# Second attention: the causal mask added to the scores in PSUM by VectorE, and row maxima turned ahead of planned searches

### Which function is being tuned?

```python
x = x + 0.5 * _L0_ffn_ref(_layernorm(x), ...)
x = x + _L0_attn_ref(_layernorm(x), ...)             # first attention, not causal
x = x + 0.5 * _L0_ffn_ref(_layernorm(x), ...)
x = x + 0.5 * _L1_ffn_ref(_layernorm(x), ...)
x = x + _L1_attn_ref(_layernorm(x), ...)             # second attention, causal
x = x + 0.5 * _L1_ffn_ref(_layernorm(x), ...)

def _L1_attn_ref(x, W_kv, g_kv, W_kdec, W_vdec, W_q, W_qdec, W_krope, W_qrope, W_o):
    ...
    q = jnp.concatenate([q_content, q_rope], axis=-1)     # 8 + 32 dimensions for each head
    k = jnp.concatenate([k_content, k_rope], axis=-1)
    scores = jnp.einsum('bhqd,bhkd->bhqk', q, k) * scale
    causal = jnp.tril(jnp.ones((Tx, Tx), dtype=bool))
    scores = jnp.where(causal[None, None], scores, -jnp.inf)
    attn = jax.nn.softmax(scores, axis=-1)
    out = jnp.einsum('bhqk,bhkd->bhqd', attn, v)
    return out.transpose(0, 2, 1, 3).reshape(Bx, Tx, -1) @ W_o
```

### What does the change do?

In units on the diagonal TensorE leaves out the mask product. VectorE waits for the scores, adds the same mask to the 128 x 128 square in PSUM in place, and signals `scores_masked`, for which ScalarE's exponential waits now. VectorE's searches and masks follow the order that the plan gives. The plan counts 240 ns of VectorE for a mask in place of 64 ns of TensorE. Within a gap between two units, a turn of the maxima is issued where the plan put it among the finds (`turn_at`), and no longer behind all of them; this part and a one-element exponential at the start of ScalarE's program hold for both attentions.

```diff
@@ -915,11 +915,16 @@
                 i, kt = groups[n]
                 return (i % 2 + 1) * BANK - group_start(i % 2, kt)
 
+            def diagonals(n):
+                i, kt = groups[n]
+                return a.causal and kt * P >= (i % 2) * BANK
+
             def plan():
 
 
 
-                early, valued, late, turned = [], [], [], []
+
+                early, valued, late, turned, turn_at = [], [], [], [], []
                 now = act = dve = 0.0
                 free_at = [0.0] * SCORE_BANKS
                 exp_at, found_at, arrived, copied = {}, {}, {}, {-1: 0.0}
@@ -978,9 +983,11 @@
                         w = group_width(u // HG)
                         paired = a.strips == 2 and last == "F" and when <= now
                         now = when + (10 if paired else cost + (5 + 0.417 * max(w, 64)) * chunks)
+                        scored = now + 210
                         if diagonals(u // HG):
-                            now += 64
-                        act = max(act, now + 210) + 0.8 * w + 70
+                            dve = max(dve, scored) + 240
+                            scored = dve + 100
+                        act = max(act, scored) + 0.8 * w + 70
                         exp_at[u] = act + 120
                         free_at[(u + k) % SCORE_BANKS] = act + 60
                         if owed is not None:
@@ -999,6 +1006,7 @@
                         act = max(act, now + 210) + 260
                         free_at[(u + k) % SCORE_BANKS] = act + 60
                         arrived[k] = act + 5500
+                        turn_at.append(f)
                         k += 1
                     else:
                         if v == (valued[-1] if valued else 0):
@@ -1014,16 +1022,17 @@
                 valued.append(v)
                 late.append(f)
                 turned.append(k)
-                return early, valued, late, turned
-
-            def diagonals(n):
-                i, kt = groups[n]
-                return a.causal and kt * P >= (i % 2) * BANK
-
-            early, valued, late, turned = plan()
+                return early, valued, late, turned, turn_at
+
+            early, valued, late, turned, turn_at = plan()
             assert late[-1] == len(pieces) and valued[-1] == len(groups) and turned[-1] == NB
             turn_gap = [next(u for u, x in enumerate(turned) if x > i) for i in range(NB)]
             whole_gap = [next(u for u, x in enumerate(valued) if x >= first_group[i + 1]) for i in range(NB)]
+
+            diagonal_units = [u for u in range(UNITS) if diagonals(u // HG)]
+
+            def masks_before(u):
+                return sum(x < u for x in diagonal_units)
 
             def score_slot(u):
                 return u + turned[u]
@@ -1064,6 +1073,7 @@
                 find_ready = sem(ph + "find_ready")
                 found = sem(ph + "found")
                 mask_set = sem(ph + "mask_set")
+                scores_masked = sem(ph + "scores_masked")
                 negated = sem(ph + "negated")
                 rm_chain = sem(ph + "rm_chain")
                 rm_split = sem(ph + "rm_split")
@@ -1073,6 +1083,7 @@
                 exp_done = sem(ph + "exp_done")
                 pv_done = sem(ph + "pv_done")
                 out_copied = sem(ph + "out_copied")
+                warmed = sem(ph + "warmed")
                 out_stored = [sem(ph + f"out_stored{s}") for s in range(SLOTS)]
                 pieces_of = [[(c, x, strip, *run) for x in range(2) for run in stretches([p[x] for p in products], a.longest)
                               for strip in range(a.strips)] for c, products in enumerate(a.products)]
@@ -1242,9 +1253,6 @@
                                                         operand(ke, s, c, j, r, kt * P, (kt + 1) * P),
                                                         operand(qe, s, c, j, r, c0, c1),
                                                         start=(c == 0), stop=(c == chunks - 1))
-                                if c == 0 and diagonals(n):
-                                    nc.tensor.matmul(big[:, score_bank(slot), c0 - half * BANK:c0 - half * BANK + P],
-                                                     ident_bf[:], mask_kq[:], start=False, stop=False)
                             last.then_inc(scores_ready, 1)
 
                         def pv(n):
@@ -1269,12 +1277,13 @@
                             while v < valued[u]:
                                 pv(v)
                                 v += 1
-                            while f < late[u]:
-                                find(f)
-                                f += 1
-                            while k < turned[u]:
-                                turn_rowmax(k)
-                                k += 1
+                            while f < late[u] or k < turned[u]:
+                                if k < turned[u] and f >= turn_at[k]:
+                                    turn_rowmax(k)
+                                    k += 1
+                                else:
+                                    find(f)
+                                    f += 1
                             if u == 0:
                                 pe.wait_ge(ones_in, 16 * SLOTS * a.strips)
                             if u < UNITS:
@@ -1284,22 +1293,39 @@
                     def _(dve):
                         if a.causal:
                             dve.wait_ge(mask_set, 2)
-                        for i in range(NB):
+                        def search(i, n):
                             x = i % 2
-
-                            wait(dve, rm_split, i - 1)
-                            for n, (j, t, w) in enumerate(finds[x]):
-                                dve.wait_ge(find_ready, find_no(i, n) + 1)
-                                src = big[:, find_bank(i, n):find_bank(i, n) + 2, :].rearrange("p a n -> p (a n)")
-                                at = j * CT + t
-                                if not a.causal:
-                                    nc.vector.tensor_reduce(rowmax[:, x, at:at + 1], src[:, 0:w], AX.X, ALU.max,
-                                                            negate=True).then_inc(found, FOUND)
-                                    continue
-                                wait(dve, found, (find_no(i, n) - FIND_SLOTS + 1) * FOUND)
-                                nc.vector.tensor_tensor_reduce(masked_scores[:, find_no(i, n) % FIND_SLOTS, 0:w], src[:, 0:w], unmasked[:, S - w:S], 1.0, NEG,
-                                                               ALU.add, ALU.max,
-                                                               maxes[:, x, at:at + 1]).then_inc(found, FOUND)
+                            j, t, w = finds[x][n]
+                            if n == 0:
+                                wait(dve, rm_split, i - 1)
+                            dve.wait_ge(find_ready, find_no(i, n) + 1)
+                            src = big[:, find_bank(i, n):find_bank(i, n) + 2, :].rearrange("p a n -> p (a n)")
+                            at = j * CT + t
+                            if not a.causal:
+                                nc.vector.tensor_reduce(rowmax[:, x, at:at + 1], src[:, 0:w], AX.X, ALU.max,
+                                                        negate=True).then_inc(found, FOUND)
+                                return
+                            wait(dve, found, (find_no(i, n) - FIND_SLOTS + 1) * FOUND)
+                            nc.vector.tensor_tensor_reduce(masked_scores[:, find_no(i, n) % FIND_SLOTS, 0:w], src[:, 0:w],
+                                                           unmasked[:, S - w:S], 1.0, NEG, ALU.add, ALU.max,
+                                                           maxes[:, x, at:at + 1]).then_inc(found, FOUND)
+
+                        def mask(u):
+
+                            i, kt = groups[u // HG]
+                            c0 = group_start(i % 2, kt) - (i % 2) * BANK
+                            dve.wait_ge(scores_ready, score_slot(u) + 1)
+                            tile = big[:, score_bank(score_slot(u)), c0:c0 + P]
+                            nc.vector.tensor_tensor(tile, tile, mask_kq[:], ALU.add).then_inc(scores_masked, 1)
+
+                        f = 0
+                        for u in range(UNITS):
+                            for i, n, half in pieces[f:late[u]]:
+                                if (half + 1) * BANK >= finds[i % 2][n][2]:
+                                    search(i, n)
+                            f = late[u]
+                            if diagonals(u // HG):
+                                mask(u)
 
                     @block.scalar
                     def _(act):
@@ -1315,6 +1341,9 @@
                             nc.scalar.copy(rm_turned[:, i % 2, :],
                                            big[0:3 * NFIND, score_bank(slot), 0:P // 2].bitcast(BF16)).then_inc(exp_done, 1)
 
+                        act.wait_ge(started, 1)
```

(7 more changed lines are left out.)

### Where does the old version spend its time?

The page is one execution under the profiler, slowest core; times in us unless marked ns, Lnnn a source line. Parts: engine busy times, 40 slices in busy tenths (PEclk is TensorE's granted clock), DMA queues, the critical chain, the costliest instruction groups (busy, mean ns, idle before and its releaser), DMA issues. The chain is left out here.

```text
span 2378.8 us, 32621 instructions
## 1 busy us (share of the span) xinstructions
PE 1856.6 (78%) x10773; PEld 811.3 (34%) x10773; DVE 1635.0 (69%) x2675; ACT 1313.5 (55%) x2675; POOL 434.8 (18%) x559
## 2 busy tenths in 40 slices
PE   1673749999999999668475577773689999999974
PEld 0452302222222222136354452321234444444423
DVE  5885658999999999231797249994366666666613
ACT  1452517888888888624442524551346656566532
POOL 1002520000000000050000239992000000000002
PEclk9776959999999999969677568885889999999977
DMA  1000320101010100110000104444424333343121
GB/s 48 1 1 25 66 68 20 30 20 31 19 32 19 33 19 19 27 34 0 1 0 1 33 20 156 153 156 129 127 68 122 109 116 97 114 119 110 55 48 36
DMA packets 80716, 135.85 MB, mean 57 GB/s; under 512 B 16313, under 2 KB 65359, under 8 KB 72865
## 3 DMA queue, kind: packets, MB, share of 16 engines
q1 hardware_dynamic: 77900, 132.82, 19.4%
q10 hardware_dynamic: 2656, 1.05, 0.2%
HBM read 88.44 MB, written 45.38 MB: 56 GB/s over the span
## 5 line engine op out<-in xcount | busy, mean ns | idle before, releaser
L1336 ACT ACTIVATE p_probs<-banks 128x512 f32<-128x512 f32 (+3 forms) x1792 | 875.3, 554 | 321.2 <-PE banks L1241 309.7
L1241 PE MATMUL banks<-p_q,p_k 51*128 51x512 bf16 (+8 forms) x2560 | 709.6, 353 | 34.2 <-issue 18.9
L1296 DVE TENSOR_REDUCE p_rowmax<-banks 128x1 f32<-128x1024 f32 x512 | 602.3, 1220 | 55.6 <-PE banks L1217 41.9
L1217 PE MATMUL banks<-p_k,p_q 48*128 48x512 bf16 (+4 forms) x1792 | 527.4, 370 | 80.1 <-DMA p_k<-first_k_parts 30.7
L1300 DVE CUSTOM_DVE_ANT_0 p_masked_scores<-banks,p_unmasked 128x896 f32<-128x896 f32 (+7 forms) x512 | 381.1, 757 | 259.2 <-issue 205.5
L1259 PE MATMUL banks<-p_probs,p_v 128*32 128x512 f32 (+3 forms) x3584 | 433.1, 560 | 6.2 <-ACT p_outs L1309 5.4
L1241 PEld LDWEIGHTS banks<-p_q,p_k 51*128 51x128 bf16 (+2 forms) x2560 | 231.8, 97 | 524.2 <-ACT p_probs L1336 332.6
L1217 PEld LDWEIGHTS banks<-p_k,p_q 48*128 48x128 bf16 (+1 forms) x1792 | 130.1, 97 | 235.4 <-DVE p_rowmax L1296 70.8
L709 DVE TENSOR_TENSOR p_parts<-p_rest,p_parts 128x512 bf16<-128x512 f32 x96 | 134.5, 1401 | 21.6 <-ACT p_parts L729 19.3
L257 POOL TENSOR_TENSOR rstd<-var_eps,minus_half 128x8 f32<-128x8 f32 x28 | 45.9, 1639 | 539.5 <-DVE var_eps L235 539.5
L738 POOL TENSOR_TENSOR p_whole<-p_rot 128x512 f32<-128x512 f32 x80 | 128.2, 1603 | 68.3 <-DVE p_rot L703 38.4
(11 more groups left out here) (192 smaller groups left out, 2018.7 us busy)
## 6 DMA issues: line engine op xcount, KB each, us to landing
p_q<-second_q_parts SPq DMA_DIRECT2D x96, 320.0 KB
p_k<-second_k_parts SPq DMA_DIRECT2D x96, 320.0 KB
second_k_parts<-p_parts SPq DMA_DIRECT2D x32, 384.0 KB, 2.5
second_q_parts<-p_parts SPq DMA_DIRECT2D x32, 384.0 KB, 2.5
attention_out<-p_outs SPq DMA_DIRECT2D x256, 18.0 KB
p_k<-first_k_parts SPq DMA_DIRECT2D x64, 64.0 KB
p_o_t<-attention_out SPq DMA_DIRECT2D x32, 128.0 KB
first_k_parts<-p_parts SPq DMA_DIRECT2D x32, 96.0 KB, 1.9
```

Of the source, the lines that this page charges most:

```text
L1217: last = nc.tensor.matmul(big[:, find_bank(i, n) + half, 0:w], operand(qe, s, 0, j, r, q0, q0 + P), operand(ke, s, 0, j, r, c0, c0 + w), s ...
L1241: last = nc.tensor.matmul(big[:, score_bank(slot), c0 - half * BANK:BANK], operand(ke, s, c, j, r, kt * P, (kt + 1) * P), operand(qe, s, c ...
L1296: nc.vector.tensor_reduce(rowmax[:, x, at:at + 1], src[:, 0:w], AX.X, ALU.max, negate=True).then_inc(found, FOUND)
L1336: nc.scalar.activation(probs[:, n % PROBS, heads[u % HG], c0:BANK], big[:, score_bank(slot), c0:BANK], ACT.Exp, scale=scale).then_inc(exp_ ...
```

### How long did it take before?

| | |
|---|---|
| time, median of 3 runs | 2384.68 us (2384.66 to 2386.48) |
| profiled execution, its own time | 2380.96 us |
| its span | 2378.8 us |
| granted TensorE clock, mean | 0.874 |
| busy: TensorE, VectorE, ScalarE, GpSimd | 1856.6, 1635.0, 1313.5, 434.8 us |
| mask products (L1246) | 512, 111.2 us busy, mean 221 ns |
| searches of the second attention (L1300) | 512, 381.1 us busy, mean 757 ns |

### What did the forecast say?

The prediction took TensorE to fill the second attention's time. From 2384.7 us it took 33 us (31 for mask products, 2 for turns) and added 45 us of waits for VectorE: 2397 us, range 2358 to 2424 us.

### Faster or slower?

Change in run time: +3.0%.

The changed kernel took 2455.87 us (median of 4 runs, 2449.04 to 2460.41) where the kernel before took 2384.67 us: ratio 1.0297, interval 1.0267 to 1.0328. It is 71 us slower. The forecast was 2397 us, in a range of 2358 to 2424 us. In the trace of the kernel before, the exponentials of the second attention run from 1658.7 to 2289.4 us of the span, somewhat wider than the 1700 to 2275 us given above.

What follows compares the result with a forecast made beforehand.

Steps and rivals of the forecast that it cites:

- TensorE sets the pace where the change acts: Second attention: TensorE fills the time, 98.77 of 100 us busy; dropping 512 mask products gains 31 us if it alone sets pace.
- The addition takes 292 ns: VectorE, second attention: each 128x128 mask addition from PSUM takes 292 ns, 148 us for all 512.
- VectorE goes to 90% busy: In the rows' 550 us, about 464 additions, 135 us, take VectorE from about 65% to about 90% busy.
- The seven searches counted against a diagonal: Beside an odd half's diagonal, 1911.2 to 1923.4 us: seven searches plus sixteen additions make 12.7 us of VectorE work in 12.2.
- A mask waits behind a search, and the exponential and the bank with it: Diagonal units: in-order VectorE delays an addition up to 1.2 us behind a search; exponential and score bank wait, then TensorE.
- 31 us off TensorE against 45 us of waits, 14 us net: Second attention: 512 mask products at 0.06 us save 31 us; 32 half passes waiting about 1.4 us for VectorE cost 45.
- One or two us from the turns and the table: Turning the maxima earlier and loading the exponential's table early gain one or two us, an estimate; 2 in the sum.
- The planner can move searches to tiles without a diagonal: VectorE's queue: some searches, not all, can move off the diagonals; no size of its own in the sum.

### Why the direction was right and the size was wrong

The changed kernel took 2455.9 us against 2384.7 us, where 2397 us was forecast. That it is slower was forecast, but most of the loss has a cause that the forecast did not have. The main cause of the loss is a collision of transfers that the prediction did not look for: with one wait added in SyncE's queue, that keeps the loads of later operands out of the DRAM round trip of the row maxima, the changed kernel took 2393.2 us, 63 us less. The kernel before, with three of those loads moved into the round trip and no other edit, took 2422.2 us against the 2386.6 us measured beside it, 36 us more.

The chain is this. The plan of the order was given a new price for a mask, 240 ns of VectorE in place of 64 ns of TensorE, and put value products earlier. The output of a half pass was complete some 6 us earlier, counted from the first exponential of the next one. SyncE, which stores it and then issues loads in its own order, issued them just as the maxima of the next half pass went out. Then 1.34 MB moved beside the maxima's 12 KB store and 12 KB load, where it had been 0.07 MB; the round trip took 9.5 us in place of 5.7 us; TensorE stood still for 2.5 us before the first score of each odd half pass; and in nine of eleven pairs it then ran at half clock, for 3.4 us in five of them and longer in four (these figures are from eleven pairs in the middle of the attention). A pair of half passes took 43.9 us in place of 37.5 us.

Point by point:

- *TensorE sets the pace where the change acts.* Right: with the loads held and the mask on TensorE it is busy 449 of 450 us at full clock (443 in the kernel before). With the mask on VectorE it is busy 424 of 450 us even with the loads held: it then waits for others.
- *The addition takes 292 ns.* Right: 295 ns. *VectorE goes to 90% busy.* Wrong: 77% with the loads held (346 of 450 us), 69% in the changed kernel (312 of 450 us). The step added whole recorded durations to a busy share, but records overlap: two additions in a row cover 0.49 us, and one begins as the search's read-out does. By busy time per pair (29.9 us with the loads held, 24.1 us before, 32 additions), an addition adds 0.18 us. The seven searches counted against a diagonal lie 2 us later than it; the diagonal's own 12.5 us (1909.0 to 1921.5 us by its exponentials) hold 7.8 us of searches, which with sixteen additions comes to the same full load.
- *A mask waits behind a search, and the exponential and the bank with it.* Right in kind: scores to exponential went from 0.13 to 1.09 us. But letting the mask pass the last search cut the wait before it from 0.63 to 0.23 us and left the time at 2455.4 us, where TensorE still stood 1.5 us before the first score of an odd half (2.5 us without that edit).
- *31 us off TensorE against 45 us of waits, 14 us net.* Mis-sized: measured with the loads held, the mask on VectorE costs 26.7 us net (2393.2 against 2366.4 us). The gain was sized rightly: in the eleven pairs the starts of a unit's two score products of 512 columns lie 0.278 us apart with a mask product between them (the kernel before) and 0.220 us without one (loads held, mask on VectorE), and the difference is 0.06 us for the narrower ones too, some 30 us for 512. So the waits are what was too small: about 56 us in place of 45, an estimate from 26.7 and 30.
- *One or two us from the turns and the table.* Mis-sized: 17.5 us (2369.0 against 2386.6 us). By the first exponentials of the second attention, 7 us are there at its first half pass, 13 us at its fourth, 18 us at its end. A turn that no longer stands behind finds shortens the start of an attention, when each next half pass waits for its maxima; this reading is argued. The table can give little of it: each load takes 1.28 us, and one in each attention moved out of the way of the first exponential.
- *The planner can move searches to tiles without a diagonal.* That was all that was said of the new order, and the sum had no term for what else it does. This unspoken step failed, and it is the one that mattered: a term put at nothing measured 63 us. The order was treated as a matter of TensorE, VectorE and ScalarE; it also sets when output is complete, and by SyncE's queue when transfers start. With the mask back on TensorE and the new order kept, the kernel still took 2443.3 us.

Without the collision the changed kernel took 2393.2 us, close to the 2397 us forecast. That is partly luck: a gain of 17.5 us where 2 were put, and a price of the mask of 26.7 us where 14 were, miss in opposite directions.

The sum by runs, each a difference of medians: new order and turns, loads out of the way and mask on TensorE, -20.1 us; mask to VectorE, +26.7 us; collision, +62.7 us; together +69.3 us, against +71.2 us measured. The kernel before itself read 2383.6 to 2386.6 us from one series of runs to the next, which is the size of what is left over. Taken the other way round (collision with the mask on TensorE) the collision is 76.9 us and the mask 12.6 us, probably because part of the mask's cost hides in the wait for the maxima.

With the mask on TensorE, the new order and 512 additions on VectorE that nothing waits for, the kernel took 2439.9 us, against 2443.3 us without them. So they cost nothing, but in an order that has the collision: TensorE's idle time before the first score of an odd half fell from 2.57 to 0.51 us. How the 26.7 us divide into VectorE's occupancy and the longer way to the exponential is open. An addition by GpSimd to the scores in place was not tried.

On the DMA side the Trainium skill has a rule that bears on this. Its page "DMA: Bandwidth & Descriptors", section "Issuing engines are not separate DMA queues", says that transfers started by different engines run on the same 16 DMA engines and interleave. The trace agrees: the maxima were issued by ScalarE and the loads by SyncE, and the 12 KB load of the maxima took 4.33 us to its last packet in place of 1.88 us. The page "TensorE: Matmul & The Clock Gate", section "HAM oscillation — how this bites in real kernels", describes a kernel whose waits for DMA lower the clock again and again; here the granted clock was 0.54 in the 3.7 us behind the stall and 1.00 before it.

### What carries over to other kernels?

When the order of work on one engine is planned anew, list what each in-order queue does in consequence, DMA-issuing queues first: what becomes complete earlier, which transfers that lets go, and which short round trip on the critical path they will then share the DMA engines with. A small transfer that many things wait for should have its time window kept free by an explicit wait of the bulk loads; that one wait was worth 63 us of 2456 here. An experiment that keeps the order and undoes the operation tells at once what the order does and what the operation does.

### What did the runs show of the hardware?

- A store of 12 KB from issue to last packet: 1.12 us beside a quiet queue, 3.06 us with 1.34 MB of loads from another engine's queue in the same 9.5 us. A load of 12 KB: 1.88 and 4.33 us.
- After a stretch of 2.7 us in which TensorE did 0.05 us of work, the clock fell to half for 3.4 us, in which TensorE was busy throughout, and was then back at full. A score product of 512 columns was recorded at 0.63 us there in place of 0.38 us. Of eleven such waits in the changed kernel, of 1.8 to 3.0 us, nine were followed by half clock.
- Additions of 128x128 in PSUM on VectorE: each record 295 ns, two in a row 0.49 us.
- A product of 128 columns between two score products into the same bank was recorded at 221 ns and moved the second one's start by 58 ns.
